# Router weights folded into earlier weights, and idle products in the last batch

**Profile.** The page is one execution under the profiler, slowest core; times in us unless marked ns, Lnnn a source line. Parts: engine busy times, 40 slices in busy tenths (PEclk is TensorE's granted clock), DMA queues, the critical chain, the costliest instruction groups (busy, mean ns, idle before and its releaser), DMA issues.

```text
span 749.6 us, 15200 instructions
## 1 busy us (share of the span) xinstructions
PE 682.1 (91%) x5080; PEld 504.4 (67%) x5080; DVE 521.9 (70%) x1493; ACT 411.3 (55%) x850; POOL 276.4 (37%) x309
## 2 busy tenths in 40 slices
PE   3789999999999998629999999899999999999984
PEld 1556666666666766429999998656766676666653
DVE  2267787777777787565557557458797887978644
ACT  3557787878788785524344643335453545445342
POOL 1111333334343433343656554542350624424020
PEclk9999999999999999759999999999999999999997
DMA  8300000000010000043432221210102020000001
GB/s 221 103 5 5 19 19 19 19 19 19 19 26 15 22 18 19 16 107 105 144 104 81 73 72 47 78 56 1 31 27 57 0 57 6 24 29 1 28 1 57
DMA packets 51028, 33.16 MB, mean 44 GB/s; under 512 B 14468, under 2 KB 47480, under 8 KB 50712
## 3 DMA queue, kind: packets, MB, share of 16 engines
q1 hardware_dynamic: 45372, 22.35, 11.1%
q0 software_dynamic: 4416, 9.09, 3.4%
q10 hardware_dynamic: 1164, 0.76, 0.4%
HBM read 18.90 MB, written 14.72 MB: 45 GB/s over the span
## 4 chain that ended last, share of the span: by engine, by line
PE 74%; DVE 11%; issue 5%; ACT 5%; DMA 2%; POOL 2%; ACTq 0%; DVEq 0%; POOLq 0%; SPq 0%
PE p_ps_a L1542 13%; PE ps_y L1139 9%; PE p_ps_s L482 4%; PE p_ps_r L493 4%; PE p_ps_s L1529 4%; PE p_ps_s L1531 4%; PE p_ps_s L1530 4%; DVE p_prob L808 3%; PE ps_h L1129 3%; ACT p_xn L684 2%; PE ps_h L1130 2%; PE ps_h L1131 2%; PE p_ps_m L537 2%; PE p_ps_r L498 2%; PE p_ps_m L527 2%
## 5 line engine op out<-in xcount | busy, mean ns | idle before, releaser
L1666 ACT ACTIVATE p_prob<-p_ps_s,p_top_n 128x1024 f32<-128x1024 f32 x64 | 71.4, 1116 | 130.2 <-DVE p_top_n L1747 130.2
L1542 PE MATMUL p_ps_a<-p_prob,p_xs 128*128 128x512 f32 x256 | 121.4, 596 | 1.7 <-DVE p_xs L1755 1.7
L1747 DVE TENSOR_REDUCE p_top_n<-p_ps_s 128x1 f32<-128x1024 f32 x64 | 77.9, 1218 | 26.1 <-PE p_ps_s L1531 25.6
L1102 POOL DMA_INDIRECT yt_dram<-y_sb,to x74 | 72.1, 975 | 61.9 <-DVE y_sb L1250 44.8
L808 DVE TENSOR_TENSOR p_prob<-p_ps_s,p_causal 128x1024 f32<-128x1024 f32 x64 | 78.2, 1222 | 16.9 <-PE p_ps_s L482 16.3
L376 POOL DMA_INDIRECT xs_dram<-p_send,p_row_i x64 | 64.7, 1011 | 38.1 <-ACT p_send L775 17.8
L385 POOL TENSOR_TENSOR p_x_lo<-p_xnT,p_x_hi 128x512 fp32r<-128x512 f32 x16 | 20.4, 1273 | 152.0 <-ACT p_xnT L662 152.0
L1139 PE MATMUL ps_y<-w,hid 128*128 x592 | 72.1, 275 | 0.5 <-DVE y_sb L1250 0.5
L1542 PEld LDWEIGHTS p_ps_a<-p_prob,p_xs 128*128 128x128 f32 x256 | 45.1, 190 | 38.9 <-issue 36.8
L1529 PE MATMUL p_ps_s<-p_x_hi,p_k_hi 128*128 128x512 f32 x128 | 67.5, 527 | 2.9 <-ACT p_prob L1666 2.4
L1139 PEld LDWEIGHTS ps_y<-w,hid 128*128 128x128 f32 x592 | 69.2, 192 | 0.7 <-issue 0.7
(11 more groups left out here) (275 smaller groups left out, 1604.2 us busy)
## 6 DMA issues: line engine op xcount, KB each, us to landing
xe<-xs_dram SPq DMA_DIRECT2D x37, 129.0 KB, 2.2
out<-p_o_sb SPq DMA_DIRECT2D x16, 256.0 KB, 2.4
p_back<-yt_dram SPq DMA_DIRECT2D x7, 512.0 KB, 4.2
w<-in_L_ffn_w SPq DMA_DIRECT2D x12, 256.0 KB, 4.9
yt_dram<-y_sb,to POOLq DMA_INDIRECT x74
xs_dram<-p_send,p_row_i POOLq DMA_INDIRECT x64, 2.4
we<-in_L_ffn_We SPq DMA_DIRECT2D x4, 256.0 KB, 2.9
be<-in_L_ffn_be SPq DMA_DIRECT2D x1, 1024.0 KB, 5.4
```

Source lines behind the costliest of these rows:

```text
L1102: pool.indirect_dma_start(out=m.yt_dram, in_=y_sb[(j - 1) % NY][:, s, :], in_offset=None, out_offset=bass.IndirectOffsetOnAxis(ap=to[(j - ...
L1542: mm = pe.matmul(half(ps_a, hf), xs[i][:, :], half(prob[i], hf), start=(kt == 0), stop=(kt == TPB - 1))
L1666: act.activation(prob[(8 * u + kt) % NP][:, :], ps_s[kt % 2][:, :], ACT.Exp, bias=top_n[:, kt:kt + 1], accum_out=sum_s[:, kt:kt + 1]).then ...
L1747: dve.tensor_reduce(top_n[:, kt:kt + 1], ps_s[kt % 2][:, :], AXX, ALU.max, negate=True).then_inc(S["top"], 1)
```

**Timings so far.**

- median of 3 runs: 752.44 us (750.81 to 754.29)
- the profiled execution's own time: 751.46 us
- span of the profile: 749.6 us
- TensorE matmul busy: 682.1 us, 91%
- VectorE busy: 521.9 us, 70%
- ScalarE busy: 411.3 us, 55%
- GpSimd busy: 276.4 us, 37%
- TensorE's share of the chain that ended last: 74%
- VectorE's share of it: 11%

**Task.**

```python
h = x @ W_tok + pe                                       # 29 features in, 128 out
h = h + silu(n(h) @ W_G + group_norm(retention(n(h)))) @ W_O
h = h + moe(n(h))             # moe: its own layer norm; top 1 of 6 experts (128 -> 512 -> 128)
h = h + attention(n(h))
h = h + mean_routed_linear(n(h))                         # top 1 of 16 experts for each sequence

# router of moe, on the normalized h (n is a layer norm)
raw = n(h) @ w_gating                                    # 128 x 6
expert = argmax(softmax(raw))
```

**Change tried.** The centred router weights (w_gating less its column mean) are multiplied once, at the start, into the token weights, the position table and W_O. Six more columns of the token product and a folded position table give the first part of the logits; the product of the activations `act_T` with the folded W_O gives the second. Their sum is the logits. The turn of h, its copy by ScalarE and the product with 96 columns go. Loads of W_O and w_gating move to another queue. In the last batch, TensorE gets products whose result isn't used.

```diff
-    wgate = sb("wgate", [P, LP])
+    wgate = sb("wgate", [P, E0])
...
     def h0(n):
+            cols = P if n < 2 else P + E0
             for c in range(GT):
-                mm = pe.matmul(ps_s[:, c, 0:P], xT[c * FT:(c + 1) * FT, :], w_tok[c * FT:(c + 1) * FT, :],
-                               start=True, stop=True)
+                mm = pe.matmul(ps_s[:, c, 0:cols], xT[n % 2][c * FT:(c + 1) * FT, :],
+                               w_tok[c * FT:(c + 1) * FT, 0:cols], start=True, stop=True)
...
     def carry(n, c):
-            elif c == 1 and valid(n - 2):
-                pe.wait_ge(S["hT"], n - 1)
             elif c == 2 and valid(n - 2):
-                pe.wait_ge(S["route"], 6 * (n - 2) + 3)
+                pe.wait_ge(S["route"], 7 * (n - 2) + 1)
...
-        def turn_h(n):
-            for c in range(GT):
-                i = n * GT + c
-                mm = pe.transpose(ps_j[:, c * P:(c + 1) * P], h[:, i * P:(i + 1) * P], ident[:, :])
...
         def logits(n):
-            pe.wait_ge(S["hT"], n + 1)
+            pe.wait_ge(S["act_T"], n + 1)
             if valid(n + 2):
                 pe.wait_ge(S["state"], states(n + 2, 1))
+            else:
+                pe.wait_ge(S["state"], states(GROUPS - 1, 3))
+                pe.wait_ge(S["row"], 3 * n)
             for c in range(GT):
-                mm = pe.matmul(ps_j[:, c * LP:(c + 1) * LP], hT[:, c * P:(c + 1) * P], wgate[:, :],
+                mm = pe.matmul(ps_j[:, c * E0:(c + 1) * E0], act_T[:, c * P:(c + 1) * P], wog[:, :],
                                start=True, stop=True)
...
         def step(n):          # TensorE
             if nx1:
                 query(n + 1)
+            if n == -1:
+                folds()
...
-            if p2:
-                turn_h(n - 2)
...
         def setup():
+            pe.wait_ge(pos_done, 16)
+            for bank, k in ((ps_m[1], 0), (ps_r, GT)):
+                for c in range(GT):
+                    mm = pe.transpose(bank[:, c * P:(c + 1) * P], pe_c[:, k + c, :], ident[:, :])
+                mm.then_inc(S["fold_ps"], 1)
+            pe.wait_ge(S["setup_sb"], 2)
+            pe.transpose(ps_j[:, 0:P], w_tok[:, 0:P], ident[:, :])
+            pe.transpose(ps_j[:, P:2 * P], wo[:, :], ident[:, :]).then_inc(S["fold_ps"], 1)
+
+        def folds():
+            pe.wait_ge(S["fold"], 1)
+            pe.wait_ge(zero_done, 1)
+            pe.matmul(ps_m[1][:, 0:E0], m.ones[:, :], wgate[:, :], start=True, stop=True).then_inc(S["fold_ps"], 1)
+            pe.wait_ge(S["wgate"], 1)
+            pe.wait_ge(S["fold"], 3)
+            for k in range(TPB + 2):
+                mm = pe.matmul(ps_r[:, k * E0:(k + 1) * E0], turned(k), wgate[:, :], start=True, stop=True)
+            mm.then_inc(S["fold_ps"], 1)
+            pe.wait_ge(S["fold"], 6)
+            pe.wait_ge(S["h0"], 2)
+            for n in (0, 1):
+                for c in range(GT):
+                    mm = pe.matmul(ps_s[:, c, n * E0:(n + 1) * E0], xT[n][c * FT:(c + 1) * FT, :],
+                                   w_tok[c * FT:(c + 1) * FT, P:P + E0], start=True, stop=True)
+            mm.then_inc(S["fold_ps"], 1)
...
         def step(n):          # ScalarE
-            if p2:
-                act.wait_ge(S["hT_ps"], n - 1)
-                need(act, S["lg_ps"], n - 2)
-                copy(hT[:, :], ps_j[:, :], "hT")
...
         def route(n):         # VectorE
             dve.wait_ge(S["lg_ps"], n + 1)
-            dve.tensor_reduce(top[:, :], lp, AXX, ALU.max).then_inc(S["route"], 1)
-            dve.wait_ge(S["r2"], 4 * n + 4)
-            dve.tensor_tensor(m.lg[:, tiles, :], lp, r2[:, :].unsqueeze(2).to_broadcast([P, GT, E0]), ALU.mult
-                              ).then_inc(S["route"], 1)
+            dve.wait_ge(S["h0"], n + 1)
+            need(dve, S["route"], 7 * n)
+            dve.tensor_tensor(sums[:, :, :], lp, m.lg[:, tiles, :], ALU.add).then_inc(S["route"], 1)
+            dve.wait_ge(S["route"], 7 * n + 1)
+            dve.tensor_reduce(top[:, :], sums[:, :, :], AXX, ALU.max).then_inc(S["route"], 1)
...
         def step(n):          # VectorE
             if nx2:
+                if n >= 0:
+                    dve.tensor_tensor(m.lg[:, (n + 2) * GT:(n + 3) * GT, :], ps_s[:, :, P:P + E0],
+                                      pe_lg[:, o * GT:(o + 1) * GT, :], ALU.add)
...
+            if p2 and cur:
+                shift2(n - 2)
...
+            if n == -1:
+                turned_tables()
             if p2:
                 route(n - 2)
+                if not cur:
+                    shift2(n - 2)
+                scaled_logits(n - 2)
...
         # phase 3, TensorE
+        def spin(count):
+            for i in range(count):
+                pe.matmul(half(ps_a, 0), ident[:, :], half(h, 0), start=True, stop=True)
...
         expert(B - 2)
+        spin(3)
         turn_f(B - 1)
+        spin(1)
         route(B - 1)
+        spin(2)
         expert(B - 1)
```

More of the change, by code:

```diff
@@ L214, in phase1 @@
     token = sb("token", [P, TILES])
-    w_tok = sb("w_tok", [P, P])
+    w_tok = sb("w_tok", [P, P + E0])
+    wog = sb("wog", [P, E0])
+    pe_lg = sb("pe_lg", [P, TPB, E0])
     wq, wk, wg, wv, wo = (sb(n, [P, P]) for n in ("wq", "wk", "wg", "wv", "wo"))
@@ L227, in phase1 @@
     x_sb = [sb(f"x_sb{i}", [P, GT, FT]) for i in (0, 1)]
-    xT = sb("xT", [P, P])
+    xT = [sb(f"xT{i}", [P, P]) for i in (0, 1)]
     stat1, stat2 = (sb(f"stat{i}", [P, GT, 6]) for i in (1, 2))
@@ L256, in phase1 @@
     act_T = sb("act_T", [P, GN])
-    hT = sb("hT", [P, GN])
+    sums = sb("sums", [P, GT, E0])
     top = sb("top", [P, GT])
@@ L293, in phase1 @@
              "g_ps g v_ps v_pad kT_ps k_out score prob pv st_ps state sq cen vare var_ps rstd t1 t2 tc sig act_T "
-             "wo_ps h1 st2 r2 nm2 hT_ps hT lg_ps route pos_ps row send token").split()
+             "wo_ps h1 st2 r2 nm2 lg_ps route fold_ps fold pos_ps row send token").split()
     S = {n: sem(n) for n in names}
@@ L300, in phase1 @@
     N_TABLES = 19
-    N_FIRST, N_PROJ, N_CONST = 1 + GT, 7, 15
+    N_FIRST, N_PROJ, N_CONST = 1 + GT, 9, 13
     x_t = t["x"].rearrange("b hh w f -> (b hh w) f").rearrange("(t p) f -> p t f", p=P)
@@ L323, in sync @@
                 for c in range(0, GT, 2):
-                    sp.dma_start(w_tok[c * FT:c * FT + F_IN, :], t["L0_tok_W"]).then_inc(first_done, 16)
+                    sp.dma_start(w_tok[c * FT:c * FT + F_IN, 0:P], t["L0_tok_W"]).then_inc(first_done, 16)
                 sp.dma_start(pe_c[:, :, :], cst["pe"]).then_inc(pos_done, 16)
@@ L327, in sync @@
                   (eps_scale[:, :], cst["eps_scale"]), (average[:, :], cst["average"]),
-                  (wo[:, :], t["L0_attn_W_O"]), (before[:, :], cst["before"]), (expert_up[:, :], cst["expert_up"]),
+                  (before[:, :], cst["before"]), (expert_up[:, :], cst["expert_up"]),
                   (m.next_row[:, :], cst["region"]), (region[:, :], cst["region"]), (tile_no[:, :], cst["tile_no"]),
@@ L331, in sync @@
                   (m.gamma[:, :], t["L0_ffn_gamma"].unsqueeze(1))]
-        assert N_CONST == len(consts) + 1
+        assert N_CONST == len(consts)
         for dst, src in consts:
@@ L335, in sync @@
         sp.wait_ge(zero_done, 1)
-        sp.dma_start(wgate[:, 0:E0], t["L0_ffn_w_gating"]).then_inc(const_done, 16)
         for e in range(E0):
@@ L354, in gpsimd @@
         pool.drain().then_inc(zero_first, 1)
-        for dst in (wgate, v_pad[0], v_pad[1], m.w_r):
+        for dst in (v_pad[0], v_pad[1], m.w_r):
             pool.memset(dst[:], 0.0)
@@ L399, in gpsimd, with turned @@
             step(n)
+    def turned(k):
+        return prob[k // H][:, k % H, :]
     def tensor(pe):
@@ L453, in keys @@
             need(pe, S["k_out"], n)
+            if n == 0:
+                pe.wait_ge(S["wgate"], 1)
             project(ps_m[1], 1, n, "k_ps")
@@ L539, in project_out @@
             mm.then_inc(S["wo_ps"], 1)
-        def turn_h(n):
-            pe.wait_ge(S["h1"], n + 1)
-            need(pe, S["state"], states(min(n + 2, GROUPS - 1), 0 if n + 2 < GROUPS else 3))
-            need(pe, S["row"], 3 * n)
-            for c in range(GT):
-                i = n * GT + c
-                mm = pe.transpose(ps_j[:, c * P:(c + 1) * P], h[:, i * P:(i + 1) * P], ident[:, :])
-            mm.then_inc(S["hT_ps"], 1)
         def logits(n):
-            pe.wait_ge(S["hT"], n + 1)
+            pe.wait_ge(S["act_T"], n + 1)
             if valid(n + 2):
                 pe.wait_ge(S["state"], states(n + 2, 1))
+            else:
+                pe.wait_ge(S["state"], states(GROUPS - 1, 3))
+                pe.wait_ge(S["row"], 3 * n)
             for c in range(GT):
-                mm = pe.matmul(ps_j[:, c * LP:(c + 1) * LP], hT[:, c * P:(c + 1) * P], wgate[:, :],
+                mm = pe.matmul(ps_j[:, c * E0:(c + 1) * E0], act_T[:, c * P:(c + 1) * P], wog[:, :],
                                start=True, stop=True)
@@ L561, in places @@
         def places(n):
```

(91 more changed lines are left out.)

**Forecast.** The prediction took VectorE's routing chain, not busy TensorE, to bound first-phase steps. Full steps +4, start +2, phase end -1.5 and last batch -2.4 made 2 us longer: 754 us, range 748.5 to 758.5.

**After the run.** The kernel now needs 0.72% more time.

The kernel after takes 758.06 us (median of 5 runs, 755.53 to 759.24) against 751.1 us for the kernel before on the same chip (5 runs, 750.81 to 754.29). The ratio is 1.0072, with a 95% interval of 1.0056 to 1.0089: it is slower by 0.7%, some 5.4 us.

A forecast was written before the change was run, and what follows sets the result against it.

The forecast's parts named there:

- taking away the turn of h: First-phase step: removing the 0.41 us turn beside VectorE's masking saves nothing, since the saving falls into a TensorE wait.
- the routing chain on VectorE: First phase: a dependent sum, 0.22 us, and earlier logit scaling, 0.1 us, add 0.3 us a step, about 4 us in 12.
- The start: Between first query and gating: about 20 small weight loads and passes, less the old preparation, make it 2 us longer.
- The logits: First-phase step: 6 columns instead of 96 cut the product from 0.97 to 0.6 us, a saving ending before a wait.
- The drain: End of the first phase: the turn and its copy leave the path while the statistics stay, 1.5 us shorter.
- The last batch: Idle products keep the clock up: experts gain 1.8 us, transposes and router's product 0.6 to 0.9; 2.4 us taken.
- The forecast's comparison with the first phase: Last batch: eight transposes in 1.94 us and sixteen expert passes in 3.77 us take about twice their first-phase time.
- The sum of the forecast: Whole kernel: 4 + 2 - 1.5 - 2.4, 2 us longer, predicting 754 us.
- the half per cent that was called likeliest: Whole kernel: time changes by no more than 0.5%, chance 0.6.
- the forecast's case for faster: First phase: TensorE's work sets the step after all, 0.8 us less each, 743 us; chance of over 0.5% faster 0.15.

**Why the prediction was right and where it missed.**

Main cause, as measured: the kernel got slower by 0.7% (medians of 758.06 against 751.1 us, ratio 1.0072) because folding the router's weights costs more at the start and in VectorE's routing chain than it gives back. In the traces the start grew by 4.0 us (first retention scores at 32.6 us, not 28.6) and the twelve full steps together by 3.7 us, against 1.6 us won in the drain of the first phase and 2.4 us in the last batch.

- That taking away the turn of h gives nothing in a full step, since TensorE waits there for VectorE's masking anyway, was right. Putting the turn and its copy back left the full steps at 232.8 us; TensorE's wait behind the masking only fell from 0.55 to 0.15 us. TensorE's 91% busy time had suggested the contrary.
- That the routing chain on VectorE grows by 0.3 us in each of 12 steps, about 4 us, was right: 0.31 us a step and 3.7 us in all. With the sum beside the maximum and the scaling behind the next shift, the same operations gave 229.5 us for the full steps instead of 232.8, and the kernel, which then chooses other experts, took 752.21 us.
- The start was forecast at 2 us and measured 4.0 us. This is the step that failed. The estimate counted about 20 small passes between the first query and the gating, without a price for one and without a word on the clock. There are 38, in three products of which two wait for VectorE, and the clock was at its lower level (0.50) from about 21 to 31 us: the twenty passes of the second product took 4.43 us, 0.22 us each, where such passes with six columns take 0.115 us in a full step. Twenty passes at 0.115 us would have taken 2.3 us; this difference of 2.1 us, an estimate from the two traces' rows, has the size of the miss. Without the folding the first scores came at 29.2 us and the kernel took 752.88 us. The remaining 0.6 us were there with the moved loads and without the folding; the forecast left the loads out, and no run shows that they are the cause.
- The logits were to fall from 0.97 to 0.6 us with six columns instead of 96. They take 0.92 us. It cost nothing here, as the chain doesn't pass there, but it was a wrong price: the eight weight loads take 0.97 us with 96 columns and with six.
- The drain, forecast 1.5 us shorter because the turn and its copy leave the path, got 1.6 us shorter, and here the number is right by luck. From the last turn of tokens to the last scatter of rows it took 70.3 us after and 70.1 us before, since GpSimd's own queue of scatters sets that time. What fell is the time from the last scatter to its landing, from 4.37 to 2.47 us. The writes of padding rows beside it were issued earlier, as the routing results came 2.2 us earlier, counted from that turn; that they are the reason is likely and not shown.
- The last batch, forecast 2.4 us shorter, ended 2.4 us sooner: the clock stayed at 1.00 in the waits and the sixteen expert passes took 2.05 us instead of 3.77. With the idle products alone in the kernel before, computing ended 2.5 us sooner relative to the batch's start, but the median fell only from 751.58 to 750.99 us (ratio 0.9984, interval 0.9967 to 1.0001). The forecast's comparison with the first phase was rougher than it says: eight transposes in 1.94 us against four in 0.66 us are slower by a factor of 1.5, not about two.
- The sum of the forecast was 2 us; with the measured start it would be 3.7 us, as the terms of the traces add up. The profiled execution has 2.9 us more in two stages that the change doesn't touch, and no term of the forecast stands for them. In both TensorE ran at the clock's lower level for longer: 1.9 us longer at the beginning of the experts' phase, worth 0.9 us, and in a spell before the last attention batch, worth about 1.7 us.
- The second of these spells comes and goes between traces of work that is the same at this place. It appears in the kernel before with the idle products alone (stage of 249.9 us against 248.2), and not in the kernel with the turn put back (248.4). The executions of both kernels fall into two groups about 2 to 3 us apart, and the traces with the spell lie in the upper ones. Lower group against lower group the change costs 4.7 us (755.8 against 751.1 us), close to the 3.7 and 0.9 us of the traces. The median moved by 7.0 us because three of the five executions after lie in the upper group. Whether the change makes the spell more frequent was not settled.

The time lies in the forecast's range of 748.5 to 758.5 us, but only 0.4 us below its upper edge, with two of the five executions (758.7 and 759.2 us) above it, and outside the half per cent that was called likeliest. The forecast was added to 752.4 us, the median of three executions, where 27 give 751.6 us; this made it higher by about 1 us. So the range held in part by luck: the doubled start, 2 us, and the spell of the lower clock both point upwards and were not in the sum. The other way round, the forecast's case for faster, 0.8 us less in each of 12 steps, gives 743 us only without its other terms; with them it would be 741 us.

**What to carry to other kernels.**

An engine at 91% busy may still have idle time at the very place where work is removed from it: look at what ends the wait behind the removed work. A fold that saves large products but puts one small dependent operation into another engine's chain can lose in every step; here 0.31 us on VectorE outweighed 0.4 us of TensorE and 0.6 us of ScalarE. One-time preparation in front of the pipeline is paid except for what fits into waits that are there already, and its small passes should be priced at the clock that the start has. Where the times of a kernel fall into two groups, compare group with group before a difference of medians below 1% is explained.

**What the runs showed of the hardware.**

- Six columns instead of 96 save almost nothing: eight float32 passes took 0.92 us against 0.97 us, with 0.97 us of weight loads in both.
- Small VectorE operations of 24 elements a partition start 0.07 to 0.12 us apart when the next doesn't wait for the last, and 0.19 to 0.22 us apart when it does (151.13, 151.32, 151.53 us against 150.96, 151.03, 151.14 us). The Trainium skill, "VectorE: DVE Perf Modes", section "The DRAIN you can't avoid", says that a semaphore after each operation costs nothing extra, measured on eight copies. The traces don't contradict that: here the maximum and the sum each raise a semaphore in both orders. What differs is whether the next operation needs the last one's result, and that decided the step.
- The granted clock in the windows was 1.00 at the start of the kernel before, while products of 512 columns started 0.59 and 0.43 us apart up to about 25 us. Later, at the upper level, the same products start 0.32 and 0.24 us apart. So at the start of this trace the granted clock didn't tell the level.
- The same waits of 1.70 and 0.37 us in front of the last attention batch were followed by the lower clock in three of the six profiled executions (the kernel after, the idle products alone, no folding) and not in the other three.
- A scatter of 128 rows landed 4.37 us after its issue when the last of six writes of padding rows had been issued 0.7 us ahead of it, and 2.47 us after its issue when that had been 2.7 us.
